# A windowed-attention and FFN layer on one core: block 0's first q/k half rotated and moved in two token halves, block 1's first half projected a step earlier

## The edit

The twelve VectorE operations that rotate block 0's first half become six on tokens 0 to 255 and six on tokens 256 to 511, and the eight moves that go with them become eight for each half; scores of step 2 wait for the second eight. Block 1's first projections of q and k, their rotation, split, stores and reloads come a step earlier, the three-product warm run goes from steps 5 and 7 to step 6, and step 8 gets a run of five. The first V projection of a block in the ramp goes to the end of its step; step 19 gets a warm run of five; the split of block 2's x goes from the end of step 17 to step 18, on VectorE right behind the merge, and on GpSimd behind the split of the weights `ring_lo`. ScalarE's `weight_top` comes ahead of the other copies of its step.

```diff
--- before.py
+++ after.py
@@ -46,7 +46,7 @@
 LOAD_X = 10
 SPLIT_X = 17 - 32
 
-LOAD_2, SPLIT_2 = 16, 17
+LOAD_2, SPLIT_2 = 16, 18
 QK_LOAD = (13 - 16, 13 - 16, 3, 4)
 QK_STORES = 4 * 16
 
@@ -55,12 +55,12 @@
 
 WARM_FIRST, WARM_STEP, WARM_TIGHT = 14, 5, 3
 
-TIGHT = (5, 7)
+TIGHT = (6,)
 
 
 EARLY = (("P", 0), ("N", 0))
 
-RAMP_LAST = (("V", 1), ("P", 0), ("P", 1), ("N", 0), ("N", 1))
+RAMP_LAST = (("V", 0), ("V", 1), ("P", 0), ("P", 1), ("N", 0), ("N", 1))
 def in_middle(use):
 
     return use[0] == "N" or use == ("P", NB - 1, 0)
@@ -173,6 +173,15 @@
     return b if b != NB - 1 else None
 
 
+def qk_block(T, step, hf):
+
+
+    if hf == 0 and att_block(T + 1, step) == 1:
+        return 1
+    b = att_block(T, step)
+    return b if (b, hf) != (1, 0) else None
+
+
 def ffn_block(T, step=0):
 
     return att_block(T, FFN_AT + step)
@@ -183,7 +192,7 @@
     uses = []
     for kind, steps in (("A", QK_A), ("B", QK_B), ("V", V_STEP), ("P", PROJ_STEP), ("N", TURN_STEP)):
         for n, step in enumerate(steps):
-            b = (proj_block if kind == "P" else att_block)(T, step)
+            b = qk_block(T, step, n) if kind in "AB" else (proj_block if kind == "P" else att_block)(T, step)
             if b is not None and (b > 0 or step >= 0) and ((kind, n) in EARLY and (kind, b) != ("P", NB - 1)) == early:
                 uses.append((kind, b, n))
     return uses
@@ -377,6 +386,7 @@
         qk_out = sem("qk_out")
         qk_in = [sem(f"qk_in{i}") for i in range(NQK)]
         v_ready = sem("v_ready")
+        first_half, second_in = sem("first_half"), sem("second_in")
         score_done, copied, merged, low_ready = sem("score_done"), sem("copied"), sem("merged"), sem("low_ready")
         exp_done, probT_done, mask_done = sem("exp_done"), sem("probT_done"), sem("mask_done")
         head_done, head_read = sem("head_done"), sem("head_read")
@@ -427,13 +437,13 @@
 
             return 2 * b + hf + 1
 
-        def move_whole(eng, g, r):
+        def move_whole(eng, g, r, tok, landed):
 
             for j in range(2):
                 at, lo = HALF * (GH * g + r + 2 * j), SLOT * r
                 for qk in range(2):
-                    eng.dma_start(qk_s[g][lo:lo + HD, qk, j].bitcast(F32),
-                                  half0[64 * qk + at:64 * qk + at + HALF]).then_inc(qk_in[g], 16)
+                    eng.dma_start(qk_s[g][lo:lo + HD, qk, j, tok].bitcast(F32),
+                                  half0[64 * qk + at:64 * qk + at + HALF, :, tok]).then_inc(landed, 16)
 
         def misc_bank(kind, b, n):
 
@@ -602,12 +612,13 @@
                 sp.dma_start(s_d[0, m], wa[m][:]).then_inc(s_out, 16)
                 sp.dma_start(s_d[1, m], wb[m][:]).then_inc(s_out, 16)
 
-            sp.wait_ge(rope_sum, rotated(0, 0))
-            move_whole(sp, 0, 0)
+            for half in range(2):
+                sp.wait_ge(first_half, half + 1)
+                move_whole(sp, 0, 0, HALVES[half], (qk_in[0], second_in)[half])
             sp.wait_ge(first_done, 6)
             sp.dma_start(xT_raw[:], xT[1]).then_inc(xT_in, 16)
             for r in range(2):
-                move_whole(sp, 1, r)
+                move_whole(sp, 1, r, slice(0, TB), qk_in[1])
             store_high(0, 1)
             store_low(0, 1)
             for j in range(NRING):
@@ -615,7 +626,7 @@
 
             for T in range(STEP_END):
                 for hf in range(2):
-                    b = att_block(T, QK_B[hf] + 3)
+                    b = qk_block(T, QK_B[hf] + 3, hf)
                     if b is not None and b > 0:
                         store_high(b, hf)
                         store_low(b, hf)
@@ -634,7 +645,7 @@
                 if T == 2:
                     load_qk(0, 2)
                 for hg in range(NG):
-                    b = att_block(T, QK_LOAD[hg])
+                    b = qk_block(T, QK_LOAD[hg], hg // 2)
                     if b is not None and (b > 0 or hg == 3):
                         load_qk(b, hg)
                 b = att_block(T, SPLIT_X - 2)
@@ -789,6 +800,8 @@
                 src = qk_s[g % NQK]
                 if i == 0:
                     pe.wait_ge(qk_in[g % NQK], qk_count(g))
+                if T == 2:
+                    pe.wait_ge(second_in, 16 * MOVES)
                 k0, n = max(i - 1, 0) * P, 2 * P if i else P
                 for j in range(2):
                     for r in range(2):
@@ -931,7 +944,7 @@
                 for use in uses:
                     if use not in last:
                         misc(*use)
-                if not uses or T == FFN_AT - 1:
+                if not uses or T in (SPLIT_2 + 1, FFN_AT - 1):
                     warm(ps_ffn[2], wq_hi[:, 0, 0:P], wq_hi[:, 1, 0:TB],
                          WARM_TIGHT if T in TIGHT else WARM_STEP)
                 if T >= LAG_TURN:
@@ -1125,6 +1138,7 @@
                 act.wait_ge(gate_ready, KH * b + m + 1)
                 if b == 0:
                     act.wait_ge(qk_out, QK_STORES)
+                    act.wait_ge(second_in, 16 * MOVES)
                     for g in range(WHOLE):
                         act.wait_ge(qk_in[g], qk_count(g))
                 wait_count(act, ffn_done, UNITS * b)
@@ -1230,8 +1244,9 @@
             act.wait_ge(wattn_in[1], 16)
             for cols in (slice(0, 2 * D), slice(2 * D, 3 * D)):
                 act.activation(wq_hi[:, 1, cols], wq_f[:, 1, cols], ACT.Copy).then_inc(wattn_hi, 1)
-            act.wait_ge(rope_sum, rotated(0, 0))
-            move_whole(act, 0, 1)
+            for half in range(2):
+                act.wait_ge(first_half, half + 1)
+                move_whole(act, 0, 1, HALVES[half], (qk_in[0], second_in)[half])
             qk_top(0, 1)
             for pair in range(2):
                 act.wait_ge(first_done, 5 + pair)
@@ -1259,6 +1274,9 @@
                     copy_scores(T)
                 if 1 <= T < STEPS * NB + 1:
                     exponentials(T - 1)
+                for j in range(SLOTS):
+                    if T == RAW_STEP[j] + 1:
+                        weight_top(j)
                 for m in HIGH_STEP.get(f, ()):
                     if b is not None:
                         h0_top(b, m)
@@ -1276,12 +1294,9 @@
                     if done is not None:
                         h1_copy(done, m)
                 for hf in range(2):
-                    a = att_block(T, QK_B[hf] + 2)
+                    a = qk_block(T, QK_B[hf] + 2, hf)
                     if a is not None and a > 0:
                         qk_top(a, hf)
-                for j in range(SLOTS):
-                    if T == RAW_STEP[j] + 1:
-                        weight_top(j)
                 if T == WO_STEP:
                     act.wait_ge(wattn_in[2], 16)
                     act.activation(wo_hi[:], wo_f[:], ACT.Copy).then_inc(wattn_hi, 1)
@@ -1327,11 +1342,11 @@
             def rotations(T):
 
                 for hf in range(2):
-                    a = att_block(T, QK_A[hf] + 1)
+                    a = qk_block(T, QK_A[hf] + 1, hf)
                     if a is not None and a > 0:
                         dve.wait_ge(misc_done, MISC_NO["A", a, hf] + 1)
                         rope_first(a, hf, ps_misc)
-                    a = att_block(T, QK_B[hf] + 1)
+                    a = qk_block(T, QK_B[hf] + 1, hf)
                     if a is not None and a > 0:
                         dve.wait_ge(misc_done, MISC_NO["B", a, hf] + 1)
                         rope_second(ps_misc)
@@ -1489,7 +1504,19 @@
                 dve.tensor_tensor(dst[:, 0, :], rope_p[:, 0, :], rope_q[:, 0, :], ALU.subtract)
                 dve.tensor_tensor(dst[:, 1, :], rope_p[:, 1, :], rope_q[:, 1, :], ALU.add).then_inc(rope_sum, 1)
 
-            first_rotate(0, half0)
+            for half in range(2):
+                tok = HALVES[half]
+                dve.wait_ge(first_done, 1)
+                dve.tensor_tensor(rope_p[:, 0, tok], ps_first["A", 0][:, tok], cos_s[:, tok], ALU.mult)
+                dve.tensor_tensor(rope_q[:, 1, tok], ps_first["A", 0][:, tok], sin_s[:, tok], ALU.mult)
+                dve.wait_ge(first_done, 2)
+                dve.tensor_tensor(rope_q[:, 0, tok], ps_first["B", 0][:, tok], sin_s[:, tok], ALU.mult)
+                dve.tensor_tensor(rope_p[:, 1, tok], ps_first["B", 0][:, tok], cos_s[:, tok], ALU.mult).then_inc(rope_read, 1)
+                dve.wait_ge(rope_read, half + 1)
+                dve.tensor_tensor(half0[:, 0, tok], rope_p[:, 0, tok], rope_q[:, 0, tok], ALU.subtract)
+                dve.tensor_tensor(half0[:, 1, tok], rope_p[:, 1, tok], rope_q[:, 1, tok], ALU.add).then_inc(first_half, 1)
+            dve.wait_ge(first_half, 2)
+            dve.nop(nofuse=True).then_inc(rope_sum, 1)
             first_rotate(1, rope_p)
             dve.wait_ge(const_in, 16 * N_CONST)
             dve.tensor_scalar(take_s[:], bias_s[:], 1.0, None, ALU.is_gt)
@@ -1523,6 +1550,8 @@
                     rotations(T)
                 if T < STEPS * NB:
                     merge(T)
```

(4 more changed lines are left out.)

## The computation

```
qkv = x @ Wqkv; q, k = rope(q), rope(k)              # 16 heads of 16, eight sequences
scores = q @ k.T / 4, masked to 0 <= row - col <= 127
x = layernorm(x + softmax(scores) @ v @ Wout)
h = silu(x @ w1.T * s1) * (x @ w2.T * s2)             # 256 -> 1024
h = gelu(h @ h1.T * sh1); h = gelu(h @ h2.T * sh2)    # 1024 -> 1024, twice
out = layernorm(x + h @ w3.T * s3)
```

## Baseline

| what | before |
|---|---|
| median of three runs | 1268.52 us (1267.14 to 1268.58) |
| profiled execution | 1267.81 us, span 1265.1 us |
| granted TensorE clock, mean | 0.997 |
| TensorE busy | 1240.1 us (98%) |
| VectorE / ScalarE / GpSimd busy | 812.4 / 646.6 / 515.0 us |
| VectorE busy from 45 to 60 and from 60 to 75 us | 14.70 and 14.69 of 15 us |
| granted clock from 75 to 90 us | 0.89 |
| TensorE waits for `ring_lo` in the first 240 us | 2.0 us, twice |

### Profiler output for the unedited kernel

How to read it: one execution, slowest core, us unless ns; L and a number is a source line. 1 busy time by engine, 2 the same in 40 slices (tenths; PEclk the granted TensorE clock), 3 DMA queues, 4 the chain that set the end, 5 groups by cost and what they waited for, 6 DMA issues and landing times.

```text
span 1265.1 us, 21736 instructions
## 1 busy us (share of the span) xinstructions
PE 1240.1 (98%) x7246; PEld 999.1 (79%) x7246; DVE 812.4 (64%) x1508; ACT 646.6 (51%) x1858; POOL 515.0 (41%) x540
## 2 busy tenths in 40 slices
PE   9989999999999999999999999999999999999997
PEld 6566777778778778778777778888888888888886
DVE  6989767746856855865865852329667457557544
ACT  4767655644644644644644641456465274274332
POOL 4566423632642542542453661429554025014201
PEclk9999999999999999999999999999999999999999
DMA  6784897886886787687689967897885765674521
GB/s 164 213 236 118 258 334 266 226 286 205 225 278 206 226 269 222 205 257 252 196 230 322 346 237 269 292 340 279 319 327 188 242 214 179 210 258 166 175 92 50
DMA packets 110382, 296.49 MB, mean 234 GB/s; under 512 B 13376, under 2 KB 22208, under 8 KB 110144
## 3 DMA queue, kind: packets, MB, share of 16 engines
q1 hardware_dynamic: 110032, 294.46, 72.5%
q10 hardware_dynamic: 240, 0.66, 0.2%
HBM read 205.93 MB, written 80.22 MB: 226 GB/s over the span
## 4 chain that ended last, share of the span: by engine, by line
PE 90%; DMA 3%; DVE 2%; POOL 2%; SPq 1%; issue 1%; ACT 0%; ACTq 0%; DVEq 0%; POOLq 0%
PE bank L892 39%; PE bank L1047 24%; PE bank L981 7%; PE bank L814 5%; PE bank L802 4%; PE bank L827 4%; PE bank L719 3%; PE bank L739 2%; PE bank L728 1%; DMA ring_raw<-in_wffn 1%; PE bank L899 1%; DMA xT_raw<-in_xT 1%; DMA ring_lo<-w_lo_d 0%; PE bank L782 0%; PE bank L1022 0%
## 5 line engine op out<-in xcount | busy, mean ns | idle before, releaser
L1047 PE MATMUL bank<-op_hi,wc 128*128 128x512 f32 x880 | 281.3, 390 | 0.0
L1722 POOL TENSOR_TENSOR prob<-prob,inv 128x512 f32<-128x512 f32 x128 | 133.2, 1042 | 219.6 <-DVE inv L1376 219.6
L892 PE MATMUL bank<-h_hi,ring_hi 128*128 128x512 f32 x512 | 206.2, 403 | 2.3 <-DVE ring_lo L1445 2.0
L892 PE MATMUL bank<-h_hi,ring_lo 128*128 128x512 f32 x512 | 200.2, 391 | 0.0
L892 PE MATMUL bank<-h_lo,ring_hi 128*128 128x512 f32 x512 | 199.5, 390 | 0.0
L1098 ACT ACTIVATE prob<-merged_s,low 128x128 f32<-128x128 f32 x512 | 198.5, 398 | 0.0
L1047 PEld LDWEIGHTS bank<-op_hi,wc 128*128 128x128 f32 x880 | 165.4, 188 | 33.4
L1047 PE MATMUL bank<-op_lo,wc 128*128 128x512 f32 x440 | 171.9, 391 | 0.0
L1088 ACT ACTIVATE merged_s<-bank 128x256 f32<-128x256 f32 x192 | 63.2, 381 | 197.1 <-PE bank L802 197.1
L1454 DVE TENSOR_TENSOR op_lo<-r,op_hi 128x512 fp32r<-128x512 f32 x112 | 96.8, 868 | 48.7 <-ACT op_hi L1179 48.5
L1352 DVE COPY_PREDICATED merged_s<-take_s,bank 128x256 f32<-128x256 uint8 x192 | 73.9, 440 | 75.9 <-ACT merged_s L1088 75.5
(11 more groups left out here) (143 smaller groups left out, 2565.7 us busy)
## 6 DMA issues: line engine op xcount, KB each, us to landing
ring_hi<-w_hi_d SPq DMA_DIRECT2D x84, 512.0 KB, 5.7
ring_lo<-w_lo_d SPq DMA_DIRECT2D x84, 512.0 KB, 7.1
wc<-wc_d SPq DMA_DIRECT2D x84, 512.0 KB, 3.5
qk_s<-qk_d SPq DMA_DIRECT2D x120, 192.0 KB, 7.1
h_d<-h_s SPq DMA_DIRECT2D x64, 256.0 KB, 5.6
r<-h_d SPq DMA_DIRECT2D x64, 256.0 KB, 6.2
qk_d<-qk_hi SPq DMA_DIRECT2D x28, 512.0 KB, 6.1
wc_d<-wc SPq DMA_DIRECT2D x28, 512.0 KB, 5.0
```

The lines of the kernel that those rows point to most:

```text
L892: mm = pe.matmul(acc[:, :], w, a, start=(first and n == 0), stop=(last and n == 2))
L1047: mm = pe.matmul(ps_tile[m][:, :], wt, a, start=(o in OPENS and kk == 0 and n == 0), stop=(kk == QK - 1 and n == 2), skip_group_check=True)
L1722: pool.tensor_tensor(p[:], p[:], inv[T % 2][:].unsqueeze(2).broadcast_to([P, GH, P]), ALU.mult).then_inc(prob_ready, 1)
```

## Expected

The prediction took the ramp, the first 104.54 us, where TensorE waits for VectorE, GpSimd and DMA, to pass its gains to the whole kernel. Gains of 0.5 + 1.25 + 0.3, about 2.1 us, gave 1266.4 us, between 1263.2 and 1270.0.

## On the chip

Run time went up by 0.68%.

The changed kernel takes 1276.49 us, median of four runs (1275.56 to 1277.19), beside 1267.87 us for the kernel before (four runs, 1267.14 to 1268.58). The ratio is 1.0068, with a 95% interval of 1.005 to 1.0085: 8.6 us slower. The profiled execution took 1276.53 us with a span of 1274.7 us; the one of before took 1267.81 us with a span of 1265.1 us.

What follows compares the result with a forecast made beforehand.

Steps and rivals of the forecast that it cites:

- the earlier weight copy: First FFN block: may give 0.3 us of the 2.0 us that TensorE waited for `ring_lo`.
- Block 1's rotation a step earlier: Ramp, up to 75 us: VectorE is full (14.7 of 15 us), and the move takes nothing off it.
- V behind the transposes and the later split of x: Ramp, around step 17: 1.0 to 1.5 us gained, less something for GpSimd making `ring_lo` first.
- The 1.25 us of the forecast: Ramp, around step 17: the amount entered in the sum for block 2's later x split and V behind the transposes.
- The token halves: Ramp start: step 0's scores gain their 0.59 us wait; after the reload's delay about 0.5 us should pass.
- the reload for step 8: Ramp, step 8: issued about 1.4 us later, landing near 44.5 us instead of 43.07, mostly hidden behind VectorE's late merge.
- The slower case that was named: Ramp, step 8's scores and V of block 2: delays each costing 1.5 us and more, giving 1271.5 us.

## Afterwards

### Why the prediction was wrong

The forecast was 1266.4 us, 2.1 us faster, within 1263.2 to 1270.0; the kernel takes 1276.49 us, 8.6 us slower, outside the range. It put the whole change into the ramp (the first 24 steps, which hold attention alone). Of the lag, by which TensorE's scores start later than in the kernel before, only 3.3 us were there at the ramp's end, and 5.9 us came in the first FFN block behind it.

**The main cause is ScalarE's weight copy moved ahead of the head copy; this is the step that failed.** The forecast gave "the earlier weight copy" a gain of 0.3 us, because TensorE had waited 0.87 and 1.15 us for `ring_lo`, the low part of the next FFN weights. Moved alone in the kernel before, the copy made 1273.42 us of 1267.9, 5.5 us slower; with it put back in the changed kernel, 1276.49 us became 1271.35, 5.1 us faster. The weight copy needs a DMA that lands late, and its place in the program did not set when it ran: at step 32 it starts at 157.51 us instead of 153.06, 4.45 us later, where the kernel as a whole was 4.43 us late. What moved was the head copy (the high part of an attention output). ScalarE had made it at 149.46 us, in the time in which it then stood for the DMA; now it makes it behind the weight copy, at 158.47 us. VectorE splits the head before the weights, so both head operations now stand between the weight copy and `ring_lo`, which starts 2.18 us behind the start of the weight copy instead of 1.10. At step 32 that is the whole growth of TensorE's wait, from 0.87 to 1.96 us; at step 36, where the weights came 0.64 us earlier beside the rest, the wait grows from 1.15 to 1.59 us. Behind each the granted clock falls to 0.50 and the next eighteen products take 1.6 us more. With the copy, V of block 1 and block 1's first half of q and k all put back, the changed kernel took 1269.4 us beside 1268.26 for the kernel before.

SyncE, which issues in program order, was held by the late head as well: it gets to the next weight load at 162.62 us instead of 156.32. No run shows that this cost TensorE time. With the copy moved alone SyncE was held too, yet at step 36 TensorE showed no wait for `ring_lo` and the lag fell from 6.02 to 4.98 us. That any semaphore wait happens on the issuing sequencer before dispatch is what the Trainium skill's page "DMA: Bandwidth & Descriptors" says, in "Anatomy of one DMA — SWDGE (gpsimd) path", where it tells of DMAs issued by GpSimd; SyncE's gap from 157.1 to 159.80 us looks the same.

**Block 1's rotation a step earlier was put at nothing, and it cost.** The forecast said that the move takes nothing off VectorE's full queue; it did not ask what it adds. In step 9 two operations of the rotation, 0.60 us each, now stand on VectorE before the one that TensorE's transposes wait for: 1.38 us instead of 0.22. Next, GpSimd has the rotation (two operations of 1.27 and 1.28 us) and `ring_lo` (2.40 us) ahead of `prob`, where these stood in two steps before, and TensorE waits 1.62 us for `prob`. The lag grows by 2.4 us between steps 9 and 12. With block 1's first half of q and k back in its old steps, on both engines, the growth was gone; but then step 16 waited 2.40 us for the reload of block 1 (1.35 us in the kernel before, 1.01 in the changed kernel), the clock fell behind it, and the time was 1277.58 us, within runs that lie 7 us apart. The move is thus a trade, and no run shows a gain from it.

**V at the end of its step was judged at step 19 only.** The forecast gave 1.0 to 1.5 us to V behind the transposes and the later split of x, and read neither at step 3, where the same line moves V too. There V had filled TensorE's wait for GpSimd's first `prob`. Behind the transposes it leaves TensorE idle for 1.37 us and then runs at a granted clock of 0.50: its twelve products take 2.5 us from the first start to the last instead of 1.4, and the lag grows by 2.5 us. With V alone back at step 3 this loss went, but later waits took most of it back (1275.62 us). At step 19 TensorE's wait for the low part of x went from 1.28 to 2.20 us, since GpSimd makes `ring_lo` first. The lag fell from 4.08 to 3.28 us between steps 18 and 24, but this gain of 0.8 us is not borne out: in the four variants that keep this piece TensorE waits 2.18 to 2.63 us there, the granted clock falls behind it, and the lag rises by 0.4 to 0.6 us. The 1.25 us of the forecast are thus not shown.

**The token halves came out near the forecast, but not by its account.** Half the tokens gained 0.41 us at step 0 against 0.5. The eight more moves put off the reload for step 8 by 1.77 us against 1.4, and it was not hidden: with the halves alone TensorE waited 1.66 us for it instead of 0.23, and the lag went from -0.64 us at step 7 to 0.87 us at step 12. That kernel took 1267.8 us beside 1268.26; its interval (0.9986 to 1.0006) holds both nothing and the 0.5 us that were forecast.

**The slower case that was named** had the later reload hold step 8's scores until 47 us and GpSimd's order hold V of block 2 until 86 us. In the changed kernel step 8's scores start at 45.60 us with no wait for their reload, V of block 2 starts at 88.37 us, and what weighed most was not in it. What stays open: the parts of the ramp do not add. The changed kernel lost 3.3 us there in its profiled execution, and 6.1 us with only the weight copy put back. Each growth of the lag has its wait, but how much of it is kept until step 24 was not worked out for each part.

### What to carry to other kernels

An operation that waits for a late DMA belongs behind all work of its engine that is ready. Here, moving it up did not make it earlier; it made the rest later, and the rest then fell between the weights' arrival and their use, on a second engine too. Before a piece of work is moved by a step, look at what else each engine that handles it has in the new step, not only at the busiest one, and at every step that the same line moves. And price a wait of TensorE of over a microsecond with the slow products that may follow it: here they cost more than the wait had grown by.

### What the runs showed of the hardware that was not expected

Short waits moved the clock. After 1.96, 1.59 and 1.37 us of idle TensorE the granted clock fell to 0.50, with the first two falls costing 1.6 us each over eighteen products. The length of the wait does not decide alone: 1.62 us for `prob` at step 10 left the clock at 1.00 in the changed kernel and was followed by 0.50 in the variant with V put back; 2.20 us at step 19 of the changed kernel was followed by 1.00, and 2.19 us at the same place in that variant by 0.50. At step 3, 1.37 us of idle time was followed by 0.50 and a lag of 2.5 us more, and 1.49 us, in the variant with q and k put back, by 1.00 and 1.2 us more. This may be part of why executions of one kernel lay up to 7 us apart; no run tests it.

The issue of these small DMAs did not shrink with their bytes. Four moves took SyncE 3.09 us to issue before, eight moves of half the size 6.00 us, 0.77 and 0.75 us each. VectorE's half-size operations were no half either: 0.33 us from start to start instead of 0.60, so that twelve of them ran from 10.46 to 14.80 us, 4.3 us, where six full ones took 3.8 (10.21 to 14.03).
